# Attention plus gated experts on eight cores: side work laid out anew, V stores in pairs, tokens loaded two tiles at a time

## The diff under test

Tokens are stored on the host so that one row of a load holds two tiles (8 KB), and loaded in 32 transfers of 1 MB in place of 64 of 512 KB; a load waits until both tiles that it overwrites have been normalised. The V stores of the prologue cover two groups each, out of a staging buffer twice as large. Two weight loads are issued later in the prologue. In the head pairs V of group g is computed one slot later, C1 and C2 move by one slot, and the last C2 and V blocks go into steps 242 to 253. In the last pair the R blocks are interleaved with U and W, the M, E and X blocks are put in another order, and Z is copied to `vst2` in place of `oT`.

```diff
 def third(h, s):
     if s < 4:
-        return ("Q", h + 1, s), 8
+        return [(("Q", h + 1, s), 8)]
     if s < 8:
-        return ("NQ", h + 1, s - 4), 1
-    if s < 12:
-        more = (8, 1, 0, 0)[s - 8] if h + 1 < HP else 0
-        return ("C1", h, s - 8), 16 + more
-    return ("C2", h, s - 12), 16
+        return [(("NQ", h + 1, s - 4), 1)]
+    if s == 8:
+        return []
+    if s < 13:
+        more = (8, 1, 0, 0)[s - 9] if h + 1 < HP else 0
+        return [(("C1", h, s - 9), 16 + more)]
+    return [(("C2", h, s - 13), 16)]
...
-            "Z": 0.3, "R": 2.0}
+            "Z": 0.3, "R": 1.5}
...
-            if h < VPASS:
-                todo.append((("V", h, g), 8 * late_v(h, g)[1]))
-            todo.append(third(h, g))
+            if g and h < VPASS:
+                todo.append((("V", h, g - 1), 8 * late_v(h, g - 1)[1]))
+            todo.extend(third(h, g))
             spread(h, SLOT * g + 1, todo, SLOT - 1, SLOT - 1)
+
         at(241, h, ("NK", h + 1, NG - 1), 0, 1)
-        at(245, h, ("BC", h + 1), 0, 2)
-        at(248, h, ("C3", h), 0, 1)
+        spread(h, 242, [(("C2", h, 3), 16)], 4)
+        at(246, h, ("BC", h + 1), 0, 2)
+        if h < VPASS:
+            spread(h, 247, [(("V", h, NG - 1), 8 * late_v(h, NG - 1)[1])], 7)
+        at(254, h, ("C3", h), 0, 1)
...
     spread(h, 67, early(3)[2:] + [(("G", 0), 8), (("G", 1), 8), (("Z", 0), 4)]
-           + rest(0, 1, 2, 3) + early(4)[:1] + [(("G", 2), 1)] + early(4)[1:]
-           + [(("G", 3), 1)] + early(5) + [(("G", 4), 1)] + early(6)[:2]
-           + [(("G", 5), 1)] + early(6)[2:] + rows(0, 1) + early(7), 61)
-    spread(h, 131, [(("Z", 1), 4)] + rows(2, 3) + rest(4, 5, 6, 7)
-           + [(("M", 0), 8), (("M", 1), 8)] + rows(4, 5)
-           + [(("M", 2), 8), (("M", 3), 8)] + rows(6, 7)
-           + [(("E", k), 4) for k in range(8)], 61)
+           + early(4)[:2] + rest(0) + early(4)[2:] + rest(1) + [(("G", 2), 1)]
+           + early(5)[:2] + rest(2) + [(("G", 3), 1)] + early(5)[2:] + rest(3)
+           + early(6)[:2] + [(("G", 4), 1)] + early(6)[2:] + rows(0, 1)
+           + [(("G", 5), 1)] + early(7), 61)
+    spread(h, 131, rows(2, 3) + [(("M", 0), 8), (("Z", 1), 4)] + rest(4)
+           + [(("M", 1), 8)] + rest(5) + [(("M", 2), 8)] + rest(6)
+           + [(("M", 3), 8)] + rows(4) + rest(7) + rows(5)
+           + [(("E", k), 4) for k in range(4)] + rows(6, 7)
+           + [(("E", k), 4) for k in range(4, 8)], 61)
...
             def x_load(g):
-                for tl in range(4):
-                    w = 4 * g + tl
-                    wait_pos(e, xln, w - 7)
-                    e.dma_start(out=x_t[w % 8][:],
-                                in_=xb[w * 128:(w + 1) * 128, :]).then_inc(
-                        d_x[w % 8], 16)
+                for k in range(2):
+                    w = 4 * g + 2 * k
+                    wait_pos(e, xln, w - 6)
+                    e.dma_start(out=xq[w // 2 % 4][:],
+                                in_=xb[g, :, 2 * k * C:(2 * k + 2) * C]
+                                ).then_inc(d_x[w // 2 % 4], 16)
...
-            def v_store(g):
-                e.wait_ge(vev, 4 * (g + 1))
+            def v_store(k):
+                e.wait_ge(vev, 8 * (k + 1))
+                o = k % 2 * 3120
                 e.dma_start(
-                    out=vscr[1:4, :, g * 520:(g + 1) * 520].rearrange(
+                    out=vscr[1:4, :, k * 1040:(k + 1) * 1040].rearrange(
                         "h p x -> p h x"),
-                    in_=vst[:, (g % 2) * 1560:(g % 2) * 1560 + 1560].rearrange(
-                        "p (h x) -> p h x", h=3)).then_inc(d_vo[g % 2], 16)
+                    in_=vst[:, o:o + 3120].rearrange(
+                        "p (h x) -> p h x", h=3)).then_inc(d_vo[k % 2], 16)
...
-                if g:
-                    v_store(g - 1)
+                if g and g % 2 == 0:
+                    v_store(g // 2 - 1)
...
-                if g == 10:
+                if g == 14:
                     e.dma_start(out=wkq_s[1][:], in_=wkq[1]).then_inc(
                         d_wkq[1], 16)
-                if g == 13:
+                if g == 15:
                     e.dma_start(out=wv1, in_=wv[:, 4096:8192]).then_inc(
                         d_wv1, 16)
...
                 elif kind == "Z":
-                    e.tensor_copy(oT[tt][:, 0:512], pb[:, 0:512]
+                    e.wait_ge(d_v2[tt], 8 * VPASS * NG)
+                    e.tensor_copy(vst2[tt][:, 0:512], pb[:, 0:512]
                                   ).then_inc(pr_free, 1)
...
-                if tl == 0 and g >= 2:
-                    e.wait_ge(d_vo[g % 2], 16 * (g // 2))
+                if tl == 0 and g >= 4 and g % 2 == 0:
+                    e.wait_ge(d_vo[g // 2 % 2], 16 * (g // 4))
...
-                if j == (183 if h + 1 < HP else 35):
+                if j == (199 if h + 1 < HP else 35):
                     e.wait_ge(pr_free, BLK["C1", h, 3] + 1)
```

More of the change, by code:

```diff
@@ L199, in din @@
         return nc.dram_tensor(name, shape, dt, kind="ExternalInput").ap()
-    xb, xc = din("xb", [L, C]), din("xc", [1, C])
+    xb, xc = din("xb", [NG, 128, 4 * C]), din("xc", [1, C])
     wkq = din("wkq", [HP, 128, 2 * C])
@@ L231, in build_fused @@
         d_wkq = sems("d_wkq", 2)
-        d_x, d_sp, d_xg = sems("d_x", 8), sems("d_sp", 3), sems("d_xg", 3)
+        d_x, d_sp, d_xg = sems("d_x", 4), sems("d_sp", 3), sems("d_xg", 3)
         d_cos, d_sin = sems("d_cos", 2), sems("d_sin", 2)
@@ L306, in build_fused @@
         with contextlib.ExitStack() as px:
-            x_t = [px.enter_context(nc.sbuf_tensor(f"x{i}", [128, C], F32))
-                   for i in range(8)]
+            xq = [px.enter_context(nc.sbuf_tensor(f"x{i}", [128, 2 * C], F32))
+                  for i in range(4)]
+        x_t = [xq[i // 2][:, i % 2 * C:(i % 2 + 1) * C] for i in range(8)]
         oqm = T("oqm", [128, NT * C], BF16)
@@ L400, in head_cols @@
         def head_cols(t, g, tl):
-            o = (g % 2) * 1560
-            return t[:, o:o + 1560].rearrange(
-                "p (h t a x) -> p h t a x", h=3, t=4, a=2)[:, :, tl, :, 0:64]
+            o, tl = g // 2 % 2 * 3120, g % 2 * 4 + tl
+            return t[:, o:o + 3120].rearrange(
+                "p (h t a x) -> p h t a x", h=3, t=8, a=2)[:, :, tl, :, 0:64]
         TRN = {("X", 10): 0, ("X", 11): 1, ("T", 12): 2, ("T", 13): 3,
@@ L497, in vb_load @@
                     if hp < 4:
-                        e.wait_ge(d_vo[i], 16 * 8)
+                        e.wait_ge(d_vo[i], 16 * 4)
                     else:
@@ L531, in sync_program @@
                 xg_load(NG + i)
-            v_store(NG - 1)
+            v_store(NG // 2 - 1)
             e.wait_ge(d_sp[0], 16 * 6)
@@ L570, in gpsimd_program @@
             e.memset(ones2[:], 1.0).then_inc(consts, 1)
-            for t in (vst[:, 0:3120], Vb[0][:], vst2[0][:], vst2[1][:]):
+            for t in (vst[:, 0:6240], Vb[0][:], vst2[0][:], vst2[1][:]):
                 e.memset(t.rearrange("p (k x) -> p k x", x=65)[:, :, 64:65],
@@ L575, in gpsimd_program @@
             e.dma_start(out=wkq_s[0][:], in_=wkq[0]).then_inc(d_wkq[0], 16)
-            e.wait_ge(d_x[3], 16)
+            e.wait_ge(d_x[1], 16)
             e.dma_start(out=wv_s[:, 0:4096], in_=wv[:, 0:4096]
@@ L630, in residual @@
                 e.dma_start(out=xres[tt % 4][:],
-                            in_=xb[tt * 128:(tt + 1) * 128, :]).then_inc(
+                            in_=xb[tt // 4, :, tt % 4 * C:(tt % 4 + 1) * C]
+                            ).then_inc(
                     d_xr[tt % 4], 16)
@@ L889, in tail_side @@
                     k = tt % 4 * 128
-                    i = e.matmul(p[:], oT[tt // 4][:, k:k + 128],
+                    i = e.matmul(p[:], vst2[tt // 4][:, k:k + 128],
                                  wp_s[:, o:o + 512], start=True, stop=True)
@@ L1145, in tile_stats @@
                 g, tl = divmod(w, 4)
-                e.wait_ge(d_x[w % 8], 16 * (w // 8 + 1))
+                e.wait_ge(d_x[w // 2 % 4], 16 * (w // 8 + 1))
                 stats(x_t[w % 8], bnb[w % 2], mvb[g % 2][:, 2 * tl:2 * tl + 2]
@@ L1532, in vector_program @@
                     elif kind == "V":
-                        values_take(h, s)
+                        values_take(h, name[2])
                     elif kind == "NK":
@@ L1852, in run_fused @@
             shared, csb=np.ascontiguousarray(begin.reshape(128, -1)),
-            xb=np.ascontiguousarray(x[b][order]),
+            xb=np.ascontiguousarray(x[b][order].reshape(
+                NG, 4, 128, C).transpose(0, 2, 1, 3).reshape(NG, 128, 4 * C)),
             xc=np.ascontiguousarray(x[b, 0:1]),
```

## The program it belongs to

```python
# x: (2, 8192, 1024); 16 heads of 64
h = layernorm(x)
qkv = (h @ w_qkv).reshape(B, L, 3, 16, 64)
q, k = rope(q), rope(k)
att = softmax(q @ k.T / 8) @ v              # per head, not causal
x = x + att.reshape(B, L, C) @ w_proj + b_proj
h = layernorm(x)
g = softmax(top2(h[:, 0, :] @ Wr.T))        # gates from token 0, 8 experts
x = x + h + sum_e g[e] * (h @ A[e].T) @ Bw[e].T     # rank 64 each
```

## The kernel as it stood

| | |
|---|---|
| time, three runs | 2462.07, 2470.74, 2573.9 us (median 2470.74) |
| the profiled execution | 2460.31 us, span of its slowest core 2458.8 us |
| busy shares of the span | TensorE 91%, ScalarE 94%, VectorE 30%, GpSimd 20% |
| exponential (L1735) | 2048 instructions, 2088.8 us busy in all |
| chain that ended last | ScalarE 45%, TensorE 37%, issue 12%, VectorE 3%, DMA 2% |
| DMA, first 200 us | share 0.89 to 1.02 of the 16 engines |
| median time to landing, an x tile of 512 KB | 10.5 us |
| median time to landing, a V store of 390 KB | 12.2 us |

### One profiled run, no edit

How to read it: one execution, slowest core, us unless ns; L and a number is a source line. 1 busy time by engine, 2 the same in 40 slices (tenths; PEclk the granted TensorE clock), 3 DMA queues, 4 the chain that set the end, 5 groups by cost and what they waited for, 6 DMA issues and landing times.

```text
span 2458.8 us, 67858 instructions; the slowest of 8 cores (2447.8 to 2458.8 us)
## 1 busy us (share of the span) xinstructions
PE 2227.0 (91%) x25647; PEld 1140.2 (46%) x25937; DVE 747.1 (30%) x1701; ACT 2305.1 (94%) x2433; POOL 486.8 (20%) x395
## 2 busy tenths in 40 slices
PE   5988999999999999899999999899999889888998
PEld 2443444544444444444444444444444444444444
DVE  5885222223222322222222221232222211134225
ACT  6987999999999999999999999999999999989982
POOL 2221221122111211122111221121112212212020
PEclk9999999999999999999999999999999999999999
DMA  9998354324332443335442544354434431301012
GB/s 247 269 285 243 104 163 116 103 74 146 118 101 75 134 137 111 91 83 147 118 110 66 161 110 109 69 127 124 119 97 118 140 105 65 90 19 36 36 36 103
DMA packets 104274, 289.19 MB, mean 118 GB/s; under 512 B 26635, under 2 KB 41101, under 8 KB 86934
## 3 DMA queue, kind: packets, MB, share of 16 engines
q1 hardware_dynamic: 99638, 265.43, 36.7%
q0 software_dynamic: 4320, 19.40, 3.9%
HBM read 255.20 MB, written 40.08 MB: 120 GB/s over the span
## 4 chain that ended last, share of the span: by engine, by line
ACT 45%; PE 37%; issue 12%; DVE 3%; DMA 2%; ACTq 1%; SPq 0%; DVEq 0%; POOL 0%; POOLq 0%
ACT PT L1735 42%; PE O L821 11%; PE S L801 11%; PE PR L684 4%; PE PR L990 2%; PE VP L729 2%; PE PR L840 1%; ACT PT L1628 1%; DMA x<-xb 1%; DVE t L1194 1%; PE PR L693 1%; PE PR L874 1%; ACTq L425 1%; DMA vscr<-Vb 1%; ACT xg L1652 1%
## 5 line engine op out<-in xcount | busy, mean ns | idle before, releaser
L1735 ACT ACTIVATE PT<-S,Mb 128x1024 bf16<-128x1024 f32 x2048 | 2088.8, 1160 | 47.2 <-PE S L804 42.2
L801 PE MATMUL S<-Qb,Kb 64*128 64x512 bf16 x2048 | 787.4, 385 | 136.5 <-ACT PT L1735 103.0
L821 PE MATMUL O<-Vb,PT 128*128 128x65 bf16 x16384 | 862.9, 196 | 5.0 <-DVE oqm L1318 3.0
L821 PEld LDWEIGHTS O<-Vb,PT 128*128 128x128 bf16 x16384 | 618.3, 98 | 471.8 <-issue 471.7
L804 PE MATMUL S<-Qb,Kb 64*128 64x512 bf16 x2048 | 802.0, 392 | 0.0
L588 POOL TENSOR_TENSOR t<-sh,sin 128x512 f32<-128x512 f32 x160 | 203.1, 1269 | 1506.2 <-DVE sh L1188 1506.2
L801 PEld LDWEIGHTS S<-Qb,Kb 64*128 64x128 bf16 x2048 | 189.7, 93 | 593.8 <-issue 570.9
L684 PE MATMUL PR<-xg,wkq 128*128 128x512 bf16 x1056 | 354.0, 385 | 7.4 <-ACT xg L1652 1.3
L1188 DVE LOAD_MASK_SELECT sh<-PR x160 | 2.2, 14 | 820.8 <-PE PR L684 619.3
L990 PE MATMUL PR<-wp_s,xg 128*128 128x256 bf16 x1024 | 180.5, 272 | 17.2 <-DVE t L1194 16.6
L804 PEld LDWEIGHTS S<-Qb,Kb 64*128 64x128 bf16 x2048 | 189.5, 93 | 0.1
(11 more groups left out here) (172 smaller groups left out, 1145.0 us busy)
## 6 DMA issues: line engine op xcount, KB each, us to landing
xg<-xscr SPq DMA_DIRECT2D x112, 1024.0 KB, 7.9
x<-xb SPq DMA_DIRECT2D x64, 512.0 KB, 10.5
cos<-cosK SPq DMA_DIRECT2D x112, 256.0 KB, 3.3
sin<-sinK SPq DMA_DIRECT2D x112, 256.0 KB, 4.3
xscr<-xg SPq DMA_DIRECT2D x16, 1024.0 KB, 12.6
Vb<-vscr SPq DMA_DIRECT2D x28, 520.0 KB, 8.3
xres<-xb POOLq DMA_DIRECT2D x16, 512.0 KB, 4.1
out<-xp SPq DMA_DIRECT2D x16, 512.0 KB, 2.6
```

The costliest lines, as they stand in the source:

```text
L801: e.matmul(s[:, 0:512], k[0:64, kt * 128:(kt + 1) * 128], q[0:64, qc * 512:(qc + 1) * 512], start=True, stop=True, tile_position=(0, 0))
L821: i = e.matmul(OA[ab][:, j * 65:(j + 1) * 65], PT[J % 4][:, ab * 512 + j * 128: ab * 512 + (j + 1) * 128], Vb[h % 2][:, kt * VW + ab * 65: ...
L1735: e.activation(out=PT[J % 4][:], in_=S[J % 2][:], func=AF.Exp, bias=Mb[h % 2][:, qc:qc + 1], scale=LAM).then_inc(exp_done, 1)
```

## Measured

The edit saved 0.53% of the run time.

| | before | after |
|---|---|---|
| time, median of 10 runs each | 2462.78 us | 2448.49 us |
| ratio to before, 95% interval | | 0.9947 [0.9932, 0.9961] |
| span of the slowest core in the profiled execution | 2458.8 us | 2446.7 us |
| mean span of the 8 cores there | 2453.3 us | 2442.3 us |

The kernel became 0.5% faster, about 13 us. The ratio compares executions without the chip's disturbed ones, which are told by a lower clock on one die and reach 2574 us.

What follows compares the result with a forecast made beforehand. It took TensorE and ScalarE to bound the prologue, not x loads, and ScalarE's exponential to pace the attention loop. From about 2465 us, -4 (prologue), -8 (head-pair changes) and -5 (last pair) gave 2448 us, range 2430 to 2470.

Steps and rivals of the forecast that it cites:

- Prologue: Groups before attention: 8 KB rows, fewer V stores and later weight loads cut TensorE idle time, 5 us less 1, -4 us.
- The feared delay of the first tile: Prologue start: paired loads let tile 0's statistics start one tile later, 2 us by bandwidth, 1 us taken back.
- Changes of head pair: Attention loop: moved side work cuts 2.4 us extra ScalarE idle at each of seven changes, at most 17, taken -8 us.
- thin work: At head-pair changes: side work was thin, so moving the last V block and a C2 block there cuts idle time.
- the seventh change: Counted among seven equal head-pair changes, each costing 2.4 us more idle time; half of at most 17 us taken.
- Last head pair: Last pair: 10.5 us idle above the steady rate; interleaving R with next tiles spares part of VectorE's bursts, -5 us.
- The way to a slower kernel: Last 12 prologue groups: pair loads come late, 2 us each, +24 us, 2489 us; slower by over 2% had chance 0.03.

## Afterwards

### Why the prediction was right, and where its terms were not

The forecast was 2448 us, in a range of 2430 to 2470; 2448.49 us was measured. The main cause is the new layout of the side work in the attention loop together with the end of one store wait in the prologue, reduced by a collision at the last change of head pair. With the new layout alone the kernel took 2454.82 us against 2460.97, with the V stores in pairs alone 2452.87 against 2460.03. These two gains, 6.1 and 7.2 us, are together about the 13 us of the whole. The sum met the measured time; of its three terms one had the right size for a wrong reason, one had the right mechanism and missed a loss, and one was wrong. In what follows, times of stretches are means over the cores of one execution.

- Prologue, forecast -4 us (5 from relieved DMA and shorter TensorE gaps between 60 and 200 us, less 1 for the pairs of tiles); the first exponential came 5.0 us earlier. The size was nearly right, the place was not. Between 60 and 180 us ScalarE was as busy as before (55.0 and 53.9 us of 60). 3.6 us came in the last group, where ScalarE had waited up to 4.0 us for a V store that was late beside the weight loads (0.5 and 1 MB, moved together, so that their shares stay open). Pairing the stores alone, or issuing the weights later alone, gave the whole gain (first exponential at 236.2 and 236.3 us, 236.0 with the whole change). Loading x in rows of 8 KB, which was not run alone, gave nothing that shows: 236.0 and 236.2 us in the two kernels with it, 236.2 and 236.3 us in the two without it. The feared delay of the first tile is there (first statistics at 8.7 in place of 7.2 us) and was caught up by the second group of tokens, whose normalisation began at 34.0 in place of 34.8 us.
- Changes of head pair, forecast -8 us for seven places that cost 2.4 us each. By the cut at steps, each of the first six cost 1.7 us over the steady pace. They gave 1.1 us each, 6.6 us; steps 16 to 240 of the first seven pairs, which the forecast left out, gave 5.1 us. The mechanism was named too narrowly as thin work. Of the 1.1 us at a change, about half (0.57 us) is the granted clock: before, TensorE ran at 1.2 GHz for 5.6 us around a change, and matmuls added there without moving any work ended that. The rest came with the new places of the blocks: the layout alone, with the old prologue, gave the same stretches (33.74 and 230.4 us). That it is work which left the fuller steps is argued and not shown, and which moved block gave how much stays open.
- The step that failed here was to count the seventh change like the others. It had 0.3 us to give, and it lost 6.7 us. The last block of token 0's attention had moved next to the bounds of the last pair, from which the bias of its exponentials is made. That put VectorE's chain of small operations into the 9.2 us in which GpSimd adds `b_proj` to the residual. Four operations that take 0.15 to 0.24 us alone then took 1.8 to 2.4 us, ScalarE waited 6.7 us for the bounds, TensorE stood idle for 8 us, and its clock fell to half for 11.1 us (3.4 us before). With GpSimd's additions started after the bounds that change took 34.3 us in place of 40.0, and the kernel 2440.92 us.
- Last head pair, forecast -5 us from interleaving the R blocks (the last head pair's share of the projection, after which VectorE takes a tile's statistics) with the next tiles; measured +0.1 us, from the cut alone, since no run has this part by itself. The step that failed was to take a shorter burst for less time. Steps 32 to 144 of the last pair took 132.9 us before and 132.7 us after. On the slowest core of each the longest 16 steps went from 24.8 us (steps 80 to 95) to 23.2 us (steps 96 to 111): the burst moved on and what must be done before step 144 stayed. Between 2190 and 2222 us, which holds these steps, VectorE's statistics had 16.2% of the chain that ended last before and 4.1% after, the W matmuls (the other seven pairs' share) 19.2% before and 23.6% after (core 1 of both).
- The way to a slower kernel, pairs of tiles that come late, did not happen: on the slowest cores VectorE waited 17.4 us for x in the prologue, 18.4 us before, nearly all of it in the first 60 us.

By the medians the kernel gained 14.3 us, from 2462.78 us; the forecast was 17 us from an assumed 2465. That the two meet at 2448 us is in part luck. The assumed start was 2.2 us too high. By the cut at steps the changes of head pair gave nothing in sum (-6.6 and +6.7 us) in place of 8 us, and the last pair nothing in place of 5; against that stand 5.1 us inside the head pairs and 1.2 us in the first 16 steps, both left out, and 1 us more in the prologue.

### What to carry to other kernels

Cut the span at points that both traces have, and check a forecast part by part: a right sum can hide a part that loses as much as another gains. Side work is well placed in steps where TensorE has little to do: here work there kept the granted clock up, worth 0.57 us at a change, and the new places gave as much again. Before a short VectorE chain is moved that another engine waits for, look at what GpSimd does in the same microseconds; the chain's length alone does not tell its time.

### What the runs showed of the hardware

- A VectorE operation on SBUF that takes 0.15 to 0.24 us alone was held until a GpSimd addition of 2.31 us was over, one addition per operation (1.8 to 2.4 us each). The operations with two SBUF inputs and the fp32 operations with a scalar from SBUF were held; a reciprocal in SBUF (0.15 us) and copies out of PSUM (0.15 and 0.17 us) were not. The Trainium skill, "SBUF — State Buffer", section "Who interferes with whom", states that the contention lies in a port pair that VectorE and GpSimd share, an exclusive lock, and names VectorE instructions with two SBUF inputs and those in a 2-port mode, which hold it for the whole instruction; this trace agrees, in the operations that were held and in those that were not, though it does not show which mode an operation ran in.
- One such hold cost nothing: in the kernel before, the last operation of the bounds took 1.98 us on core 1 beside GpSimd's additions, and ScalarE did not wait for it. Four in a row cost 6.7 us.
- Matmuls whose sums nobody reads made the kernel 0.2% faster (ratio 0.9981, interval 0.9969 to 0.9994). The low clock around the first six changes of head pair fell from 5.6 to 0.1 us, and these changes took 3.4 us less in sum.
- Two causes can each be necessary for one wait: the store wait at the prologue's end, 1.3 to 4.0 us on seven of the eight cores, vanished on all eight when either the stores were paired or the weight loads were issued later, so undoing one part of a change would not have shown its worth.
